# Window attention after a group norm: other places for inverses, weight loads and norm moments, and another order of the k and v projections

### Which function is being tuned?

```python
def _gn(v, G=32, eps=1e-05):
    g = v.reshape(B_, H_, W_, G, C_ // G)
    m = jnp.mean(g, axis=(1, 2, 4), keepdims=True)
    s = jnp.var(g, axis=(1, 2, 4), keepdims=True)
    return ((g - m) / jnp.sqrt(s + eps)).reshape(v.shape)

def _L0_conv_ref(x, qkv_w, qkv_b, proj_w, proj_b):
    xw = ...  # windows of 7 x 11 tokens: (Bnw, 77, 192)
    qkv = xw @ qkv_w + qkv_b
    q, k, v = jnp.split(qkv, 3, axis=-1)   # each to (Bnw, 8, 77, 24)
    attn = jnp.einsum('bhnd,bhmd->bhnm', q, k) / jnp.sqrt(jnp.float32(hd))
    attn = jax.nn.softmax(attn, axis=-1)
    out = jnp.einsum('bhnm,bhmd->bhnd', attn, v)
    out = out.transpose(0, 2, 1, 3).reshape(Bnw, N, C) @ proj_w + proj_b
    return ...  # windows back to the image

x = x + _L0_conv_ref(_gn(x), qkv_w, qkv_b, proj_w, proj_b)
```

### Which lines change?

Four things move; no arithmetic is added or dropped. (1) In each slot TensorE used to project both halves of v and the first half of k ahead of the maxima, and the second half of k behind them; now it projects the first half of v and all of k ahead of them, and the second half of v behind them. ScalarE accordingly evacuates k before v. (2) The inverses of the last three steps' denominators get tiles of their own (the weight and bias tiles, which nothing reads any more), so VectorE no longer waits there for GpSimd to free `inv_all`, and this inverse stands behind that of the step whose denominators come from DRAM. (3) At the start SyncE issues the weight loads and then the four loads of `x` for the first image's moments, and ScalarE issues the loads of the bias rows and of `proj_w`; before, ScalarE issued the `x` loads and SyncE all the rest. VectorE takes the magnitudes of the weights ahead of both halves of the moments instead of between them. (4) The later images' moment steps are packed into fewer slots, most of them between `q_lo` and `k_lo`.

```diff
@@ -101,7 +101,7 @@
     return out
 
 
-M1, DEV, SQ, DEV2, M2, SEED, NEWTON, RSTD = 20, 19, 18, 17, 16, 15, 14, 13
+M1, DEV, M2, SEED, NEWTON, RSTD = 20, 19, 18, 17, 16, 14
 ROOT_BITS = 0x5F3759DF
 
 
@@ -243,6 +243,9 @@
             bank = (ps_k, ps_s[:, 0, :], ps_s[:, 1, :])[b - (N_PAIRS - LAST)]
             return bank[:, 0:NUM]
 
+        def inv_last(b):
+            return (wA, wB, bias_in)[b - (N_PAIRS - LAST)][:, 0:NUM]
+
         def by_column(t):
             return t[:, 0:NUM].rearrange("p (a t) -> p a t", t=2 * WIN_H)
 
@@ -262,14 +265,9 @@
             sp.dma_start(wA[:, :], qkv_w[0:CA, :]).then_inc(dma_w, 16)
             sp.dma_start(wB[0:CB, :], qkv_w[CA:CH, :]).then_inc(dma_w, 16)
             sp.dma_start(wB[CB:128, :], qkv_w[CA:CH, :]).then_inc(dma_w, 16)
-            sp.wait_ge(pool_const, 2)
-            b_row = qkv_b.rearrange("(a c) -> a c", a=1)
-            for row in (CB, CB + ROW_G):
-                sp.dma_start(bias_in[row:row + 1, :], b_row).then_inc(dma_w, 16)
-
-            p_rows = proj_w.rearrange("(j g d) c -> g d j c", g=NG, d=HD)
-            for g in range(NG):
-                sp.dma_start(p32[ROW_G * g:ROW_G * g + HD, :, :], p_rows[g, :, :, :]).then_inc(dma_w, 16)
+            for c in range(BLOCKS_IMG):
+                sp.dma_start(x_ring[:, BLOCKS_IMG + c, :, :].rearrange("p c d -> p (c d)"), x_rows[c, :, :])\
+                    .then_inc(dma_stat[c // 2], 16)
 
             def load_x(c, w):
                 sp.dma_start(column(c, w), x_blk[c, w, :, :]).then_inc(dma_x[c % RING], 16)
@@ -332,8 +330,8 @@
 
         @block.gpsimd
         def _(pool):
+            nc.gpsimd.memset(bias_in[:, :], 0.0).then_inc(pool_const, 1)
             nc.gpsimd.memset(p32[:, :, :], 0.0).then_inc(pool_const, 1)
-            nc.gpsimd.memset(bias_in[:, :], 0.0).then_inc(pool_const, 1)
             nc.gpsimd.memset(ident[:, :], 0.0).then_inc(pool_const, 1)
             nc.gpsimd.memset(ones[:, :], 1.0).then_inc(pool_const, 1)
             pool.wait_ge(pool_const, 4)
@@ -412,8 +410,8 @@
                     if o == N_PAIRS - LAST + 1:
                         pool.wait_ge(pool_oT, N_PAIRS - LAST)
                     reach(pool, dve_oT, o - 1 - (N_PAIRS - LAST))
-                    nc.gpsimd.tensor_tensor(o32[o % 2][:, :], num[o % NUM_BUFS][:, :], inv_all[o % INV_BUFS][:, :], ALU.mult)\
-                        .then_inc(pool_o, 1)
+                    share = inv_all[o % INV_BUFS][:, :] if o < N_PAIRS - LAST else inv_last(o)
+                    nc.gpsimd.tensor_tensor(o32[o % 2][:, :], num[o % NUM_BUFS][:, :], share, ALU.mult).then_inc(pool_o, 1)
                 if i < 0:
                     for x_s in steps_at(i - 1):
                         copy_one(x_s)
@@ -439,9 +437,14 @@
             def store_column(c, w):
                 nc.scalar.dma_start(out_blk[c, w, :, :], column(c, w)).then_inc(dma_out[c % RING][w // (NWC // 2)], 16)
 
-            for c in range(BLOCKS_IMG):
-                nc.scalar.dma_start(x_ring[:, BLOCKS_IMG + c, :, :].rearrange("p c d -> p (c d)"), x_rows[c, :, :])\
-                    .then_inc(dma_stat[c // 2], 16)
+            act.wait_ge(pool_const, 1)
+            b_row = qkv_b.rearrange("(a c) -> a c", a=1)
+            for row in (CB, CB + ROW_G):
+                nc.scalar.dma_start(bias_in[row:row + 1, :], b_row).then_inc(dma_w, 16)
+            act.wait_ge(pool_const, 2)
+            p_rows = proj_w.rearrange("(j g d) c -> g d j c", g=NG, d=HD)
+            for g in range(NG):
+                nc.scalar.dma_start(p32[ROW_G * g:ROW_G * g + HD, :, :], p_rows[g, :, :, :]).then_inc(dma_w, 16)
 
             def spread(t, rows=slice(0, 128)):
                 return t[rows, :, :, :].rearrange("p a g e -> p (a g) e")[:, :, 0:HD]
@@ -482,16 +485,16 @@
                         act.wait_ge(pool_norm, x_s - PAIRS + 1)
                     nc.scalar.activation(x_step(x_split, x_s)[:, :, 0:CH], x_step(x_norm, x_s), ACT.Copy)\
                         .then_inc(act_x, 1)
+                k = i + 1
+                if exists(k):
+                    act.wait_ge(pe_k, k + 1)
+                    nc.scalar.activation(heads(k_hi[k % 2]), heads(ps_k), ACT.Copy).then_inc(act_k, 1)
                 v = i + 1
                 if exists(v):
                     act.wait_ge(pe_v, v + 1)
                     nc.scalar.activation(v_all[v % V_BUFS][:, :, 0:HD],
                                          ps_a[0:TOK, 0:2 * CH].rearrange("p (h d) -> p h d", d=HD), ACT.Copy)\
                         .then_inc(act_v, 1)
-                k = i + 1
-                if exists(k):
-                    act.wait_ge(pe_k, k + 1)
-                    nc.scalar.activation(heads(k_hi[k % 2]), heads(ps_k), ACT.Copy).then_inc(act_k, 1)
                 o = i - O_LAG
                 if exists(o):
                     act.wait_ge(pool_o, o + 1)
@@ -546,10 +549,15 @@
             def parts(g):
                 return stat6[g % 2][:, :, :, :].rearrange("p h g (e t) -> p h g e t", e=2)
 
+            def stat_sums():
+                sums = ps_q[0:PART, STAT:STAT + 4 * GROUPS].rearrange("p (h g e) -> p g h e", h=2, e=2)
+                return nc.vector.tensor_reduce(st_sum[:, :], sums, AXIS.XY, ALU.add)
+
+            def mean_sums(g):
+                dve.wait_ge(pe_mean, g + 1)
+                link(stat_sums())
+
             def mean(g):
-                dve.wait_ge(pe_mean, g + 1)
-                sums = ps_q[0:PART, STAT:STAT + 4 * GROUPS].rearrange("p (h g e) -> p g h e", h=2, e=2)
-                link(nc.vector.tensor_reduce(st_sum[:, :], sums, AXIS.XY, ALU.add))
                 link(ts(of_image(mean_all, g), st_sum[:, :], 1.0 / SAMPLES, None, ALU.mult))
 
             def deviations(g):
@@ -563,20 +571,25 @@
             def second_moments(g):
                 tt(st_dev[:, :, :, :], st_sq[:, :, :, :], parts(g)[:, :, :, :, 2], ALU.add).then_inc(stat_dev, 1)
 
+            def square_sums(g):
+                dve.wait_ge(pe_var, g + 1)
+                link(stat_sums())
+
             def variance(g):
-                dve.wait_ge(pe_var, g + 1)
-                sums = ps_q[0:PART, STAT:STAT + 4 * GROUPS].rearrange("p (h g e) -> p g h e", h=2, e=2)
-                link(nc.vector.tensor_reduce(st_sum[:, :], sums, AXIS.XY, ALU.add))
                 ts(st_var[:, :], st_sum[:, :], 1.0 / (SAMPLES * N_PART), EPS, ALU.mult, ALU.add).then_inc(stat_var, 1)
 
             def seed(g):
                 dve.wait_ge(stat_var, g + 1)
                 link(ts(st_root[:, :].bitcast(I32), st_var[:, :].bitcast(I32), -0.5, float(ROOT_BITS), ALU.mult, ALU.add))
 
-            def newton_step(out):
+            def root_squared():
                 link(nc.vector.scalar_tensor_tensor(out=newton[:, :], in0=st_root[:, :], scalar=-0.5, in1=st_root[:, :],
                                                     op0=ALU.mult, op1=ALU.mult))
+
+            def times_variance():
                 link(tt(newton[:, :], newton[:, :], st_var[:, :], ALU.mult))
+
+            def next_root(out):
                 return nc.vector.scalar_tensor_tensor(out=out, in0=newton[:, :], scalar=1.5, in1=st_root[:, :],
                                                       op0=ALU.add, op1=ALU.mult)
 
@@ -601,8 +614,6 @@
             def magnitude(kind, n, t):
                 return nc.vector.tensor_reduce(big_parts[:, kind, n:n + 1], t, AXIS.X, ALU.max, apply_absolute_value=True)
 
-            for n in range(GROUPS):
-                group_stats(0, 0, n)
             dve.wait_ge(dma_w, 9 * 16)
             for kind in range(3):
                 cols = slice(kind * CH, (kind + 1) * CH)
@@ -615,18 +626,26 @@
             link(ts(big_own[:, :], big_own[:, :], 1e-30, None, ALU.max))
             ts(big_own[:, 0:2], big_own[:, 0:2], MARGIN, None, ALU.mult).then_inc(weights_big, 1)
             for n in range(GROUPS):
-                group_stats(0, 1, n)
+                group_stats(0, 0, n)
             dve.wait_ge(weights_big, 2)
             nc.vector.reciprocal(big_inv[:, 0:3], big[:, 0:3]).then_inc(dve_scales, 1)
+            for n in range(GROUPS):
+                group_stats(0, 1, n)
+            mean_sums(0)
             mean(0)
             deviations(0)
             square(0)
             second_moments(0)
+            square_sums(0)
             variance(0)
             seed(0)
-            link(newton_step(st_root[:, :]))
-            link(newton_step(st_root[:, :]))
-            newton_step(of_image(rstd_all, 0)).then_inc(stats_done, 1)
+            for _ in range(2):
+                root_squared()
+                times_variance()
+                link(next_root(st_root[:, :]))
+            root_squared()
+            times_variance()
+            next_root(of_image(rstd_all, 0)).then_inc(stats_done, 1)
             dve.wait_ge(stats_done, 1)
 
             def of_group(table, n):
@@ -695,20 +714,39 @@
                 if exists(i):
                     dve.wait_ge(pe_max, i + 1)
```

(64 more changed lines are left out.)

### Where does the old version spend its time?

How to read it: one execution, slowest core, us unless ns; L and a number is a source line. 1 busy time by engine, 2 the same in 40 slices (tenths; PEclk the granted TensorE clock), 3 DMA queues, 4 the chain that set the end, 5 groups by cost and what they waited for, 6 DMA issues and landing times.

```text
span 1424.1 us, 84387 instructions
## 1 busy us (share of the span) xinstructions
PE 1314.0 (92%) x36486; PEld 1165.8 (82%) x36486; DVE 1069.5 (75%) x2274; ACT 981.9 (69%) x1906; POOL 990.1 (70%) x1777
## 2 busy tenths in 40 slices
PE   0589999999999999999999999999999999999993
PEld 0477888888888888888888888888888888888873
DVE  7777877778777877778777887778777776666664
ACT  1577677777777777776777777767777767777650
POOL 0657777777777777777777777766777777777432
PEclk9999999999999999999999999999999999999997
DMA  9622233433334333333343333343333233322234
GB/s 204 141 45 65 56 84 77 82 81 80 87 82 84 76 83 84 82 85 80 79 84 78 83 80 86 84 82 75 84 80 60 56 64 64 62 56 56 58 61 87
DMA packets 90863, 113.08 MB, mean 79 GB/s; under 512 B 49581, under 2 KB 82509, under 8 KB 82991
## 3 DMA queue, kind: packets, MB, share of 16 engines
q1 hardware_dynamic: 83039, 74.55, 23.6%
q10 hardware_dynamic: 7456, 33.13, 13.0%
HBM read 74.80 MB, written 31.52 MB: 75 GB/s over the span
## 4 chain that ended last, share of the span: by engine, by line
PE 82%; DVE 9%; ACT 3%; issue 3%; DMA 1%; ACTq 0%; POOL 0%; SPq 0%; POOLq 0%; DVEq 0%
PE ps_a L765 13%; PE ps_b L765 13%; PE ps_q L765 13%; PE ps_k L765 12%; PE ps_a L798 10%; PE ps_s L811 9%; PE ps_s L825 5%; PE ps_k L902 3%; PE ps_q L863 3%; DVE neg_max L682 3%; ACT probs L505 2%; DVE stat L542 1%; DMA p<-in_proj_w 1%; DVE q_hi L723 1%; DVE newton L577 1%
## 5 line engine op out<-in xcount | busy, mean ns | idle before, releaser
L682 DVE TENSOR_REDUCE neg_max<-ps_s 77x16 bf16<-77x1232 f32 x256 | 369.7, 1444 | 126.4 <-PE ps_s L825 124.6
L434 POOL TENSOR_TENSOR oT_lo<-o,oT_hi 128x308 f16<-128x308 f32 x253 | 191.1, 755 | 271.3 <-ACT oT_hi L499 270.4
L505 ACT ACTIVATE probs<-ps_s,exp_shift,exp_scale 77x1232 f32<-77x1232 f32 x256 | 349.1, 1364 | 7.3 <-PE ps_s L811 6.1
L358 POOL TENSOR_TENSOR x_split<-x_norm,x_split 112x128 f16<-112x128 f32 (+1 forms) x496 | 205.0, 434 | 69.9 <-ACT x_split L483 69.6
L488 ACT ACTIVATE v_all<-ps_a 77x384 f32<-77x384 f32 x256 | 124.5, 486 | 183.5 <-PE ps_a L765 181.0
L415 POOL TENSOR_TENSOR o<-num,inv_all 128x308 f32<-128x308 f32 x256 | 216.3, 845 | 10.1 <-DMA inv_all<-den_dram 9.3
L765 PE MATMUL ps_a<-wv_hiA,xT 128*128 128x192 f16 x1024 | 210.7, 246 | 6.6 <-ACT num L471 4.2
L798 PE MATMUL ps_a<-probs,v_all 77*32 77x77 f32 x8192 | 194.5, 233 | 1.3 <-issue 1.3
L765 PE MATMUL ps_k<-xT,wqk_hiA 128*128 128x154 f16 x1024 | 189.8, 233 | 0.1
L701 DVE TENSOR_TENSOR k_lo<-ps_k,k_hi 128x308 f16<-128x308 f32 x256 | 123.1, 481 | 87.5 <-ACT k_hi L494 85.9
L765 PE MATMUL ps_b<-wp_hi,oT_hi 128*112 128x192 f16 x684 | 179.5, 262 | 8.1 <-DVE x_ring L688 6.9
(11 more groups left out here) (151 smaller groups left out, 3730.0 us busy)
## 6 DMA issues: line engine op xcount, KB each, us to landing
inv_all<-den_dram SPq DMA_DIRECT2D x1012, 38.5 KB, 2.3
x_ring<-in_x SPq DMA_DIRECT2D x256, 115.5 KB
out<-x_ring ACTq DMA_DIRECT2D x248, 115.5 KB
den<-num SPq DMA_DIRECT2D x253, 4.8 KB
den_dram<-inv SPq DMA_DIRECT2D x253, 4.8 KB
x_ring<-in_x ACTq DMA_DIRECT2D x4, 924.0 KB, 12.0
out<-x_ring SPq DMA_DIRECT2D x1, 336.0 KB
out<-x_ring SPq DMA_DIRECT2D x2, 168.0 KB
```

What stands on the lines that cost most here:

```text
L358: return nc.gpsimd.tensor_tensor(out, a, b, ALU.subtract)
L434: nc.gpsimd.tensor_tensor(oT_tokens(oT_lo, o), by_column(o32[o % 2]), oT_tokens(oT_hi, o), ALU.subtract).then_inc(pool_oT, 1)
L505: nc.scalar.activation(probs[i % 2][:, :, :].rearrange("p g (a n) -> p g a n", a=4), scores(), ACT.Exp, bias=exp_shift[0:TOK, :], scale=ex ...
L682: nc.vector.tensor_reduce(neg_max[:, :, :, HD:HD + 1].rearrange("p a g e -> p g (a e)"), scores(), AXIS.X, ALU.max, negate=True).then_inc( ...
```

### How long did it take before?

| what | value |
|---|---|
| time, median of 3 runs | 1426.45 us (1424.04 to 1433.22) |
| profiled execution: its own time | 1425.9 us |
| profiled execution: span | 1424.1 us |
| busy: TensorE matmul | 1314.0 us (92%) |
| busy: VectorE | 1069.5 us (75%) |
| busy: ScalarE | 981.9 us (69%) |
| busy: GpSimd | 990.1 us (70%) |
| TensorE busy in 0 to 60 us | 12.15 us |
| TensorE busy in 150 to 1300 us | 1124.3 us |
| TensorE busy in the last 44 us | 20.8 us |

### What was expected?

TensorE was taken as the limit in the middle (busy 1124.3 of 1150 us), other things at both ends. 1426 - 10 - 2 - 4 + 6 = 1416, less a little given back: 1415 us, range 1403 to 1427.

### What happened to the run time?

Change in run time: -0.83%.

The kernel after takes 1415.7 us (median of 8 runs, 1411.41 to 1421.35), the kernel before 1426.41 us in the runs beside it: a ratio of 0.9917, 95% interval 0.9892 to 0.9941. The profiled execution has a span of 1409.6 us against 1424.1. It was the fastest of its eight executions, so its trace shows 14.5 us where the medians show 10.7.

The account below looks back on a forecast made before the run.

Parts of the forecast that it names:

- The tail: Last inverses at the end: own tiles and the small inverse first break the wait loop, about 1.5 turns, 10 us less.
- The start: Start of the kernel: earlier weights bring the end of the moments to 28.4 instead of 30.7, 2 us less.
- the landing of the weights: Start of the kernel: weights arrive at 12 us, where VectorE had waited for them until 20.74 us.
- the end of the moments: Start of the kernel: 12 + 3.6 + 12.8 = 28.4 instead of 30.7, counted as 2 us less.
- The first 16 slots: Slots without output projection to fill TensorE: VectorE's wait of about 0.3 us for k_hi goes away, 4 us less.
- The middle: Some 145 one-tile slots: each may lose about 0.04 us as the exponential is delayed, 6 us more.
- The price: Middle slots: half of v and its evacuation, 0.49 us against 0.43 for k, delay the exponential, 6 us more.

### Why the total was right and several of its terms were not

**The main cause.** Two of four parts carry the gain, each with about 0.4% of the time when made alone. The last three inverses no longer wait for a buffer of GpSimd's: the stretch from the last maximum to the end went from 42.66 to 33.64 us, and with this part alone the kernel took 1422.54 us against 1429.6. The later images' moment steps moved out from behind the q cast: the slots around them went from 337.99 to 327.75 us in all, and with this part alone the kernel took 1421.71 us against 1429.6. The new order of k and v costs some of it; the new start shows neither a gain nor a cost.

**The tail, forecast 10 us less: right in mechanism, 9.0 us measured.** VectorE waited 4.33, 4.35 and 4.12 us ahead of its three large inverses for GpSimd, while the small inverse that GpSimd's next product needed stood behind the first two. After, the first two large inverses start 2.67 us apart in place of 7.04. The size was mis-set in part by TensorE's clock, which the forecast did not have. These are the windows of the last three groups of wide output projections, the same matmuls, before and after:

```profile
core 0: us, PE busy (x) PEld busy (x) DVE busy (x) ACT busy (x) POOL busy (x), PEclk, DMA share, GB/s
1409.72:1412.87 3.15, 3.15 (x39) 3.15 (x40) 1.24 (x2) 0.00 (x0) 0.00 (x0) 1.00 0.83 166
1396.20:1401.75 5.55, 5.54 (x39) 5.55 (x40) 1.24 (x2) 0.00 (x0) 0.00 (x0) 0.55 0.84 172
```

They took 2.4 us more at a mean granted clock of 0.55 than at 1.00. Before, it was the shorter projections ahead of them that ran at 0.50, on the chain to the end: 20 matmuls kept TensorE busy for 3.17 of the 3.20 us from 1404.50. After, those were done by 1389.5 at 1.00, off the chain, and TensorE was busy for 0.44 of the 7.20 us ahead of the wide ones. Matmuls of this kind start every 0.16 us at 0.50 and every 0.08 at 1.00, so by estimate the low clock cost the end 1.6 us before and 2.4 after: 0.8 of the missing microsecond.

**The start, forecast 2 us less: nothing measured.** The step that failed is the landing of the weights, guessed at 12 us. They came at 16.6 us, and as both halves of the moments had been moved behind them, the moments ended 2.2 us later instead of 2 earlier (32.98 against 30.74 us). The first maximum still started at 58.30 us against 58.19. With the start alone changed the ratio was 0.9991 (0.9969 to 1.0014). The traces show where the delay went. GpSimd's subtractions for the weights' low parts now ran beside the moments' small steps, so the first normalisation started 3.1 us later (40.56 against 37.47), but no longer beside the normalisations: the first four took 0.55 to 0.56 us each in place of 0.84 to 1.15, and the fifth started only 0.9 us later (43.23 against 42.31). The new order of k and v gave back the rest. TensorE's v projection ahead of the first k, on the chain to the first maximum, before and after:

```profile
52.35 1.76 PE ps_a L765 x10
53.26 0.96 PE ps_a L789 x5
```

It starts 0.9 us later and is 0.8 us shorter, as only half of v stands there. The forecast also passed the end of the moments on to the first maximum one for one; what GpSimd ran beside VectorE was worth as much as that end, 2.2 us.

**The first 16 slots, forecast 4 us less: 0.93 measured, 1.44 with the order alone.** VectorE's wait of 0.3 us a slot for `k_hi` did go. The step that failed is to count it as the slot's time. This is the waits view from 58 to 141 us, before:

```profile
DVE k_lo L701 <- ACT k_hi L494: 5.2, 16, 0.3
PEld ps_a L765 <- issue: 3.6, 9, 0.6
PE ps_a L765 <- ACT num L471: 2.1, 6, 0.5
```

and after:

```profile
PEld ps_a L789 <- issue: 6.0, 11, 0.6
PE ps_a L789 <- ACT num L474: 4.8, 11, 0.5
```

The columns are us in total, times, longest. The 5.2 us are gone, and TensorE's wait for ScalarE to empty `ps_a` (`num`) grew from 2.1 to 4.8 us. ScalarE does this behind the exponential, which ends later now: the wait moved to the next engine in the loop. Packing the second image's moment steps cost 0.5 us of these slots as well (slots 12 to 15: 20.54 us in place of 20.03).

**The middle, forecast 6 us more: 5.6 us less in the trace.** The price itself was of the right kind and size. A one-tile slot went from 4.83 to 4.89 us, as the exponential starts 3.01 us after the maximum in place of 2.95: it stands behind the evacuation of v, which holds ScalarE for 0.39 us until the next operation, where `k_hi` held it for 0.32. Over the plain slots this is 4.65 us, with 0.93 more in the last fifteen; the two-tile slots paid too (5.34 to 5.39), which the forecast had spared. What failed is a missing term. The prediction did not price the moment steps, which the change had also moved, and they gave 10.24 us. It expected little from the middle because TensorE was busy for 1124.3 of the 1150 us from 150 to 1300. But the idle time that is left is not spread evenly: in the 63 slots around the moment steps TensorE had no matmul under way for 13.4 us before, and for 6.0 after.

**How those 10 us come about.** Behind the q cast, the first small operation of 112x32 elements lasted 0.75 us: GpSimd's product ran at that time, and the operation ended with it (984.73 beside 984.70 us). The small operations stood directly ahead of the next maximum, and delayed it: the slots with most of them took 6.45 us at the median where their like take 5.4. Right behind `q_lo`, where GpSimd is for the most part still waiting for ScalarE, the same operations take 0.18 to 0.36 us, and TensorE has the q projection to do meanwhile. With the steps packed into the same few slots but left behind the q cast, the kernel took 1438.58 us against 1428.7, and the slots around them 341.30 us in all, of which about 3 us went with a granted clock of 0.73 to 0.76 in two slots. That is no less than the 337.99 us of before, so the smaller number of slots is not the cause of the gain. Two things changed with the place, the length of the operations and what TensorE has to do beside them, and no run took them apart. The Trainium skill, page "SBUF — State Buffer", section "Who interferes with whom", says that VectorE and GpSimd share a pair of ports as an exclusive lock, which an instruction of VectorE with two SBUF inputs or in a two-port mode contends for, and that the loser is blocked for the whole of the other's instruction. The trace agrees on the operations that end with GpSimd's, and also on the others: `k_lo`, with one input in PSUM, takes 0.48 us beside a running GpSimd subtraction (966.19 and 966.28 us).

**Why the total came out.** The forecast's 6 us less at the start and in the first slots were 0.8, its 10 us less at the end 9.0, and its 6 us more in the middle were 5.6 less, with 0.9 more in the last fifteen steps. In the traces that makes 14.5 us less than before where 11 were forecast; the median lost 10.7, as the profiled execution of the kernel after was the fastest of eight. So 1415 against 1415.7 us is in part two errors that cancelled, and the range was carried by the tail.

**What stays open.** The order of k and v alone took 1439.48 us against 1429.6, 9.9 us more, while its own trace shows 3.6. In the kernel after it cannot cost that much: the kernel after with only the moment steps put back, which contains it, took 1425.03 us against 1428.7. What slowed the other executions of the order alone was not traced. So the four parts do not add up either: made alone, the tail gives 7.1 us less, the moments 7.9 less, the start 0.5 less and the order 9.9 more, together some 5.5 less, where the whole change gave 10.7. The trace with the steps packed but left behind the q cast is 14.1 us longer than that of the kernel before. Only 3.3 of them lie in the 63 slots around the moment steps, and 10.2 lie ahead of step 16, of which 3.0 ahead of the first maximum, where nothing was changed. Why TensorE's granted clock fell in four of its slots was not tested either.

### What carries over to other kernels?

Look at the length of an engine's small operations, not at their number only: where one of 32 columns takes 0.75 us in one place and 0.18 in another, see what the neighbour engine has under way when it starts, and put it where that engine waits. A wait that is removed is worth its length only if no other wait of the loop takes its place; in a loop of three engines that are nearly tied, it turned into a wait of the next. Price every part of a change, the ones that look like housekeeping too.

### What did the runs show of the hardware?

The length of a VectorE operation of 112x32 elements went from 0.19 to 0.75 us with a GpSimd instruction running, and its end fell within 0.05 us of that instruction's end. An operation of 112x128 elements took 0.32 us when alone and 0.85 behind a GpSimd product. The loads at the start vary between executions of one design: 194 GB/s over the first 58 us in the kernel before, 165 in the run with only the moments moved, whose first 16 slots then took 96.14 us where the other took 83.63. The same 39 matmul records at the end took 3.15 us at a granted clock of 1.00 (2.4 GHz) and 5.55 us at a mean of 0.55, close to the lower level of 1.2 GHz. TensorE had been busy for 3.17 of 3.20 us shortly before the first, and for 0.44 of the 7.20 us just before the second.
